# Half of the W transform of a spectral filter issued earlier, on half-height row bands

## What was changed

The W transform is split. A product now takes 32 of the transposed columns instead of 64, with an output of 32 partitions, and the outputs of two modes of neighbouring groups stand in the four bands of 32 partitions of PSUM. The half that rests on the rows of tiles 4 to 11 is issued in the steps of tiles 13 and 14 (four rounds of four products each), in place of three warming products in each of these steps; the other half stays behind the last fold. PSUM is laid out anew: three modes to a bank, six banks, so ScalarE makes six copies (five of 390 columns, one of 130) instead of four of 520. For odd groups the bands are swapped, which a second table (`swapped_fold`) undoes in the transform along H.

```diff
--- before.py
+++ after.py
@@ -62,6 +62,14 @@
 SPARE_HALVES = [(t, k) for t in range(SPARE) for k in range(NK)]
 STORES_BETWEEN = 3
 
+BANK_MODES = 3
+HALF_BANKS = -(-M // BANK_MODES)
+ROUNDS = M // 2
+EARLY_ROUNDS = {TILES - 3: range(0, 4), TILES - 2: range(4, ROUNDS)}
+
+ROUNDS_FOR_BANK = [3, 4, 5, 8, 8, 8]
+BANKS_FOR_GROUP = [2, 4, 6, 6]
+
 HIGH_RATIO, ALPHA, BETA = 0.3, 1.2, 0.8
 
 NEAR2 = 15.0 ** 2
@@ -162,6 +170,9 @@
 
         "fold": np.concatenate([fold_cos, fold_sin]),
 
+
+        "swapped_fold": np.concatenate([fold_cos, fold_sin])[(np.arange(P) // BAND ^ 1) * BAND + np.arange(P) % BAND],
+
         "back_h": np.concatenate([fold_cos.T[:, row_order()], fold_sin.T[:, row_order()]], axis=1),
 
         "back_w": GAIN_STEP * np.concatenate([re_rows, im_rows]),
@@ -260,7 +271,7 @@
 
 
 
-        half = [ps[:, 2 * g:2 * g + 2, 0:GW] for g in range(GROUPS)]
+        half = [ps[:, m // BANK_MODES, 2 * HW_ * (m % BANK_MODES):2 * HW_ * (m % BANK_MODES) + 2 * HW_] for m in range(M)]
         back_h = [ps[:, g, :].rearrange("p (m n) -> p m n", m=MG) for g in range(GROUPS)]
         spec = [ps[:, 2 * g:2 * g + 2, 0:GW].rearrange("p c (m k) -> p c m k", m=MG) for g in range(GROUPS)]
         mag_sums = ps[:, 0, 0:HW_]
@@ -442,7 +453,7 @@
             def keep_warm(products, bank=5):
 
                 for _ in range(products):
-                    nc.tensor.matmul(ps[:, bank, 0:C], idle[:, 0:P], idle, start=True, stop=True,
+                    nc.tensor.matmul(ps[:, bank, C:2 * C], idle[:, 0:P], idle, start=True, stop=True,
                                      skip_group_check=True)
 
             def filter_rows(b, block, new=None, s=0):
@@ -509,7 +520,9 @@
                             wait_until_read(new, s)
                             keep_warm(WARM_BEFORE[s], 6)
                         project(new, s)
-                        if old and not EXPANDS[s]:
+                        if s in EARLY_ROUNDS:
+                            transform_early(new, EARLY_ROUNDS[s])
+                        elif old and not EXPANDS[s]:
 
                             pe.wait_ge(added, old.at(PAIRS, PAIRS - 2))
                             keep_warm(3)
@@ -520,27 +533,42 @@
                 if new and old:
                     keep_warm(4)
 
+            def transform_rows(g, m, late):
+
+
+
+                first = 0 if late else BAND
+                for d in range(2):
+                    stands = 2 * d + ((g + (0 if late else 1)) % 2)
+                    mm = nc.tensor.matmul(half[m][BAND * stands:BAND * stands + BAND, :],
+                                          xt[:, m, 64 * d + first:64 * d + first + BAND],
+                                          matrix["cos_sin_cos_w"][:, HW_ * d:HW_ * d + 2 * HW_],
+                                          start=True, stop=True, tile_position=(0, BAND * stands),
+                                          skip_group_check=True)
+                return mm
+
+            def transform_early(b, rounds):
+
+                pe.wait_ge(folded, b.at(TILES // 2, TILES // 4))
+                if b.number > 0:
+
+                    pe.wait_ge(added, b.at(PAIRS, 0))
+                for n in rounds:
+                    for g in (2 * (n // MG), 2 * (n // MG) + 1):
+                        transform_rows(g, MG * g + n % MG, False)
+
             def transform(b):
                 pe.wait_ge(folded, b.at(TILES // 2, TILES // 2))
-                if b.number > 0:
-
-                    pe.wait_ge(added, b.at(PAIRS, 0))
-                for g in range(GROUPS):
-                    for m in range(MG):
-                        place = slice(2 * HW_ * (m % 2), 2 * HW_ * (m % 2) + 2 * HW_)
-                        for d in range(2):
-
-                            table = matrix["cos_sin_cos_w"][:, HW_ * d:HW_ * d + 2 * HW_]
-                            mm = nc.tensor.matmul(half[g][64 * d:64 * d + 64, m // 2, place],
-                                                  xt[:, MG * g + m, 64 * d:64 * d + 64], table,
-                                                  start=True, stop=True, tile_position=(0, 64 * d),
-                                                  skip_group_check=True)
+                for n in range(ROUNDS):
+                    for g in (2 * (n // MG), 2 * (n // MG) + 1):
+                        mm = transform_rows(g, MG * g + n % MG, True)
                     mm.then_inc(u_ready, 1)
                 for g in range(GROUPS):
 
-                    pe.wait_ge(u_copied, b.at(GROUPS, g + 1))
+                    pe.wait_ge(u_copied, b.at(HALF_BANKS, BANKS_FOR_GROUP[g]))
                     for c in range(2):
-                        mm = nc.tensor.matmul(spec[g][:, c], matrix["fold"], half_done[:, MG * g:MG * g + MG, c, :],
+                        mm = nc.tensor.matmul(spec[g][:, c], matrix["swapped_fold" if g % 2 else "fold"],
+                                              half_done[:, MG * g:MG * g + MG, c, :],
                                               start=True, stop=True, skip_group_check=True)
                     mm.then_inc(z_ready, 1)
 
@@ -640,10 +668,11 @@
                             write_turned(new, s)
 
             def transform(b):
-                for g in range(GROUPS):
-                    act.wait_ge(u_ready, b.at(GROUPS, g + 1))
-                    to = half_done[:, MG * g:MG * g + MG].rearrange("p (i m) c k -> p i (m c k)", i=2)
-                    nc.scalar.copy(to, half[g]).then_inc(u_copied, 1)
+                for bank in range(HALF_BANKS):
+                    act.wait_ge(u_ready, b.at(ROUNDS, ROUNDS_FOR_BANK[bank]))
+                    first, end = BANK_MODES * bank, min(BANK_MODES * bank + BANK_MODES, M)
+                    to = half_done[:, first:end].rearrange("p m c k -> p (m c k)")
+                    nc.scalar.copy(to, ps[:, bank, 0:2 * HW_ * (end - first)]).then_inc(u_copied, 1)
 
                 def square(g):
                     act.wait_ge(z_ready, b.at(GROUPS, g + 1))
```

## What the kernel has to compute

```python
x_proj = jnp.einsum('mc,bchw->bmhw', w_in, x)                 # 256 channels -> 16 modes
fs = jnp.fft.fftshift(jnp.fft.fft2(x_proj, norm='ortho'), axes=(-2, -1))
mag_avg = jnp.abs(fs).mean(axis=1)
energy = ...   # magnitudes of high frequencies summed into 180 bins of angle, smoothed
peak_angles = ...   # centres of the two strongest peaks
gain = ...     # 1.2 near the peaks, 0.8 at other high frequencies, else 1
x_enh = jnp.fft.ifft2(jnp.fft.ifftshift(fs * gain[:, None], axes=(-2, -1)), norm='ortho').real
return x + jnp.einsum('cm,bmhw->bchw', w_out, x_enh)
```

## Where the time went without the edit

| | |
|---|---|
| time, median of 3 | 1384.73 us (1384.61 to 1389.16) |
| the profiled execution | 1385.72 us, span 1383.9 us |
| TensorE busy | 1180.1 us (85%) |
| VectorE busy | 923.2 us (67%) |
| ScalarE busy | 316.4 us (23%) |
| transfers | 540.94 MB, 391 GB/s mean, main queue 97.9% of 16 engines' span |
| chain that ended last | PE 47%, DMA 25%, DVE 20%, ACT 4% |

### Its profile

One profiled execution on the slowest core, in us unless ns is written; L12 is line 12 of the kernel. 1 busy time (PEld: TensorE's weight loads), 2 busy tenths in 40 slices (PEclk: granted clock), 3 DMA queues, 4 the chain that ended last, 5 costly groups with the idle time before them and its releaser, 6 DMA issues.

```text
span 1383.9 us, 32120 instructions
## 1 busy us (share of the span) xinstructions
PE 1180.1 (85%) x13876; PEld 777.1 (56%) x13876; DVE 923.2 (67%) x1525; ACT 316.4 (23%) x833; POOL 0.2 (0%) x4
## 2 busy tenths in 40 slices
PE   7888888988898888888888898888888888889865
PEld 3564655655565564655656565554654646556553
DVE  0476685667758576685667757577585776766677
ACT  2221312222131221322222132221322213232210
POOL 0000000000000000000000000000000000000000
PEclk9999999999999999999999999999999999999998
DMA  9969999999999999999999999999999999999949
GB/s 360 395 231 415 399 410 412 392 415 394 416 409 401 411 394 413 397 410 408 390 406 393 416 399 389 398 381 414 408 390 395 391 414 406 403 412 396 414 176 363
DMA packets 148699, 540.94 MB, mean 391 GB/s; under 512 B 16848, under 2 KB 17232, under 8 KB 148432
## 3 DMA queue, kind: packets, MB, share of 16 engines
q1 hardware_dynamic: 148560, 538.89, 97.9%
HBM read 270.39 MB, written 268.44 MB: 389 GB/s over the span
## 4 chain that ended last, share of the span: by engine, by line
PE 47%; DMA 25%; DVE 20%; ACT 4%; issue 3%; SPq 1%; DVEq 0%
PE ps L482 14%; DMA x_slots<-in_x 12%; DMA out<-x_slots 12%; DVE x_slots L720 9%; PE ps L421 7%; PE ps L463 5%; PE ps L583 5%; PE ps L534 4%; PE ps L445 3%; PE ps L439 3%; PE ps L543 2%; ACT image L651 2%; DVE spectrum L836 2%; PE ps L554 1%; PE ps L566 1%
## 5 line engine op out<-in xcount | busy, mean ns | idle before, releaser
L720 DVE TENSOR_TENSOR x_slots<-ps,x_slots 128x1024 f32<-128x1024 f32 x512 | 604.0, 1219 | 159.5 <-PE ps L482 159.5
L482 PE MATMUL ps<-room,w_out_sb 32*128 32x256 f32 x4096 | 296.8, 402 | 105.9 <-DVE x_slots L720 104.8
L421 PE MATMUL ps<-x_slots,w_in_sb 128*32 128x256 f32 x4096 | 288.9, 390 | 30.3 <-DMA x_slots<-in_x 28.8
L482 PEld LDWEIGHTS ps<-room,w_out_sb 32*128 32x128 f32 x4096 | 195.2, 185 | 193.5 <-issue 187.8
L612 ACT COPY projected<-ps 128x256 f32<-128x256 f32 x256 | 95.4, 372 | 423.3 <-PE ps L421 423.3
L421 PEld LDWEIGHTS ps<-x_slots,w_in_sb 128*32 128x32 f32 x4096 | 101.9, 109 | 141.1 <-DMA x_slots<-in_x 51.2
L445 PE MATMUL ps<-mats_sb 128*128 128x256 bf16 x1028 | 156.1, 279 | 4.3 <-DMA mats_sb<-in_mats 4.3
L463 PE MATMUL ps<-mats_sb,spectrum 128*128 128x128 f32 x1024 | 146.0, 286 | 4.6 <-DVE spectrum L836 4.6
L463 PEld LDWEIGHTS ps<-mats_sb,spectrum 128*128 128x128 f32 x1024 | 126.4, 194 | 32.3 <-issue 23.2
L713 DVE TENSOR_TENSOR image<-image,ps 128x128 f32<-128x128 f32 x128 | 50.5, 395 | 131.5 <-PE ps L439 131.4
L439 PE MATMUL ps<-mats_sb,projected 128*128 128x128 f32 x512 | 112.9, 303 | 20.1 <-ACT projected L612 17.6
(11 more groups left out here) (54 smaller groups left out, 547.2 us busy)
## 6 DMA issues: line engine op xcount, KB each, us to landing
x_slots<-in_x SPq DMA_DIRECT2D x512, 512.0 KB, 10.1
out<-x_slots SPq DMA_DIRECT2D x512, 512.0 KB, 9.6
bin_counts_sb<-in_bin_counts SPq DMA_DIRECT2D x1, 1150.5 KB, 16.8
mats_sb<-in_mats SPq DMA_DIRECT2D x1, 482.0 KB, 3.6
w_out_sb<-in_w_out_t SPq DMA_DIRECT2D x8, 16.0 KB, 10.1
theta_sb<-in_theta SPq DMA_DIRECT2D x1, 65.0 KB, 9.0
reach_sb<-in_reach SPq DMA_DIRECT2D x1, 65.0 KB, 11.0
w_in_sb<-in_w_in_t SPq DMA_DIRECT2D x1, 16.0 KB, 3.3
```

The lines of the kernel that those rows point to most:

```text
L421: mm = nc.tensor.matmul(pj[BAND * j:BAND * j + BAND, :], w_in_sb[:, k, :], xs[:, b.slot(t), k, 2 * W * rows:2 * W * rows + 2 * W], start=( ...
L482: mm = nc.tensor.matmul(expanded[n % 3][:, bank, columns], w_out_sb[rows, e, P * k:P * k + P], y_sb[block % 4][rows, :], start=True, stop= ...
L720: nc.vector.tensor_tensor(rows, expanded[n % 3], rows, ALU.add).then_inc(added, 1)
```

## Timing with the edit

Faster: a run takes 0.76% less time than it did.

| | before | after |
|---|---|---|
| time, median of 5 | 1384.61 us | 1374.55 us (1372.08 to 1376.85) |
| ratio, 95% interval | 1 | 0.9924 (0.9902 to 0.9945) |
| the profiled execution's span | 1383.9 us | 1370.3 us |

The change is worth 10.1 us, 0.76%. The profiled execution of the changed kernel is the fastest of its five and ran at a mean granted TensorE clock of 0.989, the other four at 0.980 to 0.982 (1 is full speed); no trace shows what the lower clock cost them. The two spans differ by 13.6 us.

A forecast was written before the change was run, and what follows sets the result against it. Behind a batch's last turned tile a serial chain of TensorE, ScalarE and VectorE binds; over a whole batch, nearly the transfers. 0.9 us for 14 batches (12.6 us) plus 1.5 us each for first and last make 15.6 us: 1369.5 us, range 1360 to 1380.

The forecast's parts named there:

- Half of the W transform: Behind the last fold: four products side by side, so the late half takes about 1.9 us; the whole transform took 3.77 us.
- The chain's saving: Behind the last fold of each batch: 1.2 to 1.8 us come off the serial chain, say 1.5 us.
- the end of ScalarE's copies: Behind the last fold: six copies, about 2.7 us in all, end near +3.6 us; the first square starts there, not at +4.89 us.
- its largest term, the middle images: In each of 14 middle batches 0.9 us of the chain's saving reaches the end, 12.6 us in all.
- two dips of the rate: At the restart of the stores: 334 and 238 GB/s in single 2 us stretches; 0.4 and 0.86 us of data recoverable at most.
- The ends: First and last batch, whose transform nothing covers: each gains the full 1.5 us.
- The small delay: Steps of tiles 13 and 14, where TensorE waits for data anyway: a small delay from the early half is caught up.
- The way to the other side: Dips come from the order of stores and loads, not a late start; only the two ends gain, 1381 us; no separate chance.

## Afterwards

### Why the prediction was right, and where a term was wrong

- **The forecast.** It said 1369.5 us (1360 to 1380), faster by 15.6 us; the kernel took 1374.55 us, faster by 10.1 us. Direction and mechanism held; the size was too large by half. The forecast's own sum, 1384.73 less 15.6 us, gives 1369.1 us and not 1369.5 us.
- **The main cause.** Half of the W transform is gone from behind the last fold: its products there took 1.98 us instead of 3.77 us, and the first addition comes 1.79 us earlier (26.27 us behind the last fold instead of 28.05 us). With the early half put back behind the last fold, and all else of the change kept, the kernel took 1385.42 us, the time before (1.0014, 0.9999 to 1.0030).
- **The chain's saving was put at 1.5 us an image and is 1.79 us.** The prediction let the first square wait for the end of ScalarE's copies, 3.6 us behind the start of the W products. The six copies take 2.21 us in all, not 2.7, and end at 3.2 us; the products along H run beside them from 1.91 us on, and the square starts at 3.10 us. So ScalarE adds no wait, and the W products' whole saving reaches the square.
- **The gain came out smaller than the sum mainly through its largest term, the middle images: 0.9 us each in the sum, 0.63 us in the pair of traces.** There the period, from one image's last fold to the next one's, is 83.65 us before and 83.02 us after. With a delay of 1.97 us put back in the 14 middle images alone the kernel took 1384.55 us, 9.7 us more than the changed kernel by the ratios. That is 0.69 us an image, with about 0.4 to 1.0 us left open by the intervals; its trace has 0.87 us. So 0.9 us is at the upper edge of what was measured. It had been taken out of 1.26 us of data missed in two dips of the rate where the stores start again: 0.4 us in one with a transfer share of 0.82, and 0.86 us in one with a share of 1.00. The earlier start filled the first dip and left the second. Of the 1.65 us that the middle images' chain lost as a mean, 1.07 us went into the stretch from the last addition to the next last fold, which waits for loads (9.56 us instead of 8.49 us).
- **The ends were put at 3.0 us together.** With the chain shorter in the first and the last image alone, 0.9 us was left of the gain, with an interval that reaches 3 us. That term is not settled; in the profiled pair of executions the stretches outside the middle images differ by 4.7 us.
- **The small delay that the early half makes in the steps of tiles 13 and 14 was said to be caught up, and it is,** but only because loads are late. With every store cut to half its bytes, the undisturbed period was 80.80 us before and 79.67 us after the change: 1.78 us off the chain less 0.65 us, since each of the two steps is 2.26 us instead of 1.93 us long. A kernel with fewer bytes to move would pay this.
- **The way to the other side** was that the dips come from the order of stores and loads, so that only the two ends gain. The dip at the first store did go with the earlier start (share 0.87 to 1.02 in those 3 us). The second stayed, and with six stores ahead of the first load instead of four it came 3 us later and the time was the same (1372.06 us, 0.9921).
- **More of the same gave nothing here, and why is in part open.** With a further 1.5 us taken off the same chain, by leaving out half the products of the transform back along H, the kernel took 1373.87 us (0.9917, 0.9900 to 0.9933): the projection's wait for loads on TensorE rose from 37.2 to 50.5 us. But TensorE's granted clock was also at its lower level (1.2 GHz) for 61.4 us of the middle images instead of 13.7 us, and the five periods with 6.8 us of it were 1.2 us longer than the others. How much of the 1.5 us the transfers alone would have taken is not shown.

### What to carry to other kernels

Before a gain on a compute chain is added up over all stages, multiply the transfer queue's share by the span. In six kernels here that move the same bytes the product stayed at 1353.7 to 1356.7 us while the spans went from 1370.1 to 1385.8 us, so a shorter chain shrank only what lies outside it. The product is not a floor by itself, since packet records overlap (share 1.03 where fed): look stage by stage at how far the rate lies under that of a fed stretch. A dip in GB/s with a full share is no sign of idle transfers; count it as open only if a run shows that it closes. Work that moves into a stretch which waits for loads is free only as long as it waits; a run with fewer bytes shows its real price (here 0.65 us an image).

### What the runs showed of the hardware

In the second dip, single packets of 4,096 bytes took up to 1.84 us in the changed kernel's trace (at 416 to 419 us), against 0.16 us for most packets of that size. They count as busy time of the transfer engines, so the share stays near 1 while the rate falls (0.95 at 308 GB/s as a mean of the middle images). What slows them is not shown. A core alone, loading and storing at once, held 410 to 418 GB/s in stretches where it was fed. The Trainium skill's page "HBM Reference" gives about 425 GB/s for a core that streams alone, bounded by its transfer engines; the 418 GB/s that the kernel before shows in such a stretch lie 2% below it.

TensorE's clock at its lower level (1.2 GHz) for 3.4 us cost about 1.2 us in each of three periods of the changed kernel with half stores (80.87 to 80.92 us instead of 79.67 us).
